# Queries and keys turned and copied in halves, finer VectorE steps, a new step order and 38 dummy matmuls instead of 113

**Profile.** The page is one execution under the profiler, slowest core; times in us unless marked ns, Lnnn a source line. Parts: engine busy times, 40 slices in busy tenths (PEclk is TensorE's granted clock), DMA queues, the critical chain, the costliest instruction groups (busy, mean ns, idle before and its releaser), DMA issues.

```text
span 161.4 us, 3267 instructions; the slowest of 8 cores (160.2 to 161.4 us)
## 1 busy us (share of the span) xinstructions
PE 146.2 (91%) x1289; PEld 94.4 (58%) x1289; DVE 117.8 (73%) x257; ACT 92.6 (57%) x197; POOL 35.0 (22%) x68
## 2 busy tenths in 40 slices
PE   6999989979998999998988799979999979998981
PEld 2765645645644464443445565447798958786671
DVE  5078999764799999960046997276849999897773
ACT  2259699986774265799895625622064765506230
POOL 8501010001000104068000000011535734231600
PEclk9999999999999999999999999999999999999999
DMA  5879999810000000000000000000000000000001
GB/s 155 167 211 200 145 191 323 265 63 2 4 0 0 0 4 0 0 6 0 4 0 0 0 4 0 0 4 2 2 0 0 4 0 0 0 4 0 0 0 65
DMA packets 3749, 7.36 MB, mean 46 GB/s; under 512 B 1075, under 2 KB 2323, under 8 KB 3478
## 3 DMA queue, kind: packets, MB, share of 16 engines
q1 hardware_dynamic: 3444, 7.12, 17.8%
q10 hardware_dynamic: 290, 0.04, 0.2%
HBM read 6.89 MB, written 0.26 MB: 44 GB/s over the span
## 4 chain that ended last, share of the span: by engine, by line
PE 57%; DVE 26%; ACT 9%; issue 5%; POOL 2%; DVEq 0%
PE PB L360 15%; PE PB L857 8%; PE PB L583 4%; PE PB L576 4%; PE PB L384 4%; DVE NM L1270 4%; PE PB L733 3%; DVE NM L1356 3%; PE PB L389 2%; DVE PROB L1483 2%; DVE PROB L1479 2%; PE PB L355 2%; PE PB L559 2%; ACT L873 2%; PE PB L679 2%
## 5 line engine op out<-in xcount | busy, mean ns | idle before, releaser
L857 PE MATMUL PB<-OPEN 128*128 128x512 bf16 (+1 forms) x113 | 31.5, 356 | 1.5 <-DVE ONES L1211 1.5
L996 ACT ACTIVATE PROB<-PB 128x512 f32<-128x512 f32 x32 | 17.5, 603 | 4.5 <-PE PB L576 4.5
L1356 DVE TENSOR_REDUCE NM<-PB 128x4 f32<-128x1024 f32 x16 | 18.6, 1217 | 0.2 <-PE PB L559 0.2
L1148 POOL TENSOR_TENSOR RSTD<-VE,NHALF 128x1 f32<-128x1 f32 x6 | 3.5, 581 | 67.7 <-DVE VE L1239 64.2
L857 PEld LDWEIGHTS PB<-OPEN 128*128 128x128 bf16 x113 | 9.9, 100 | 11.9 <-issue 8.1
L866 ACT ACTIVATE PB<-M 128x512 f32<-128x512 f32 (+1 forms) x18 | 14.0, 789 | 2.6 <-PE PB L396 2.3
L1483 DVE TENSOR_TENSOR_SCAN PROB<-WS,PROB 128x512 f32<-128x512 f32 x8 | 11.5, 1440 | 0.3
L866 ACT ACTIVATE OTT<-PB 128x512 f32<-128x512 f32 (+1 forms) x16 | 8.2, 518 | 5.1 <-PE PB L679 1.7
L866 ACT ACTIVATE QN<-PB 128x512 f16<-128x512 f32 (+1 forms) x10 | 5.9, 593 | 7.9 <-PE PB L363 3.9
L944 ACT ACTIVATE PROB<-PB 128x512 f32<-128x512 f32 x16 | 9.3, 591 | 2.0 <-PE PB L466 1.8
L360 PE MATMUL PB<-PROB,W 128*128 128x128 f32 (+2 forms) x72 | 10.3, 282 | 0.1
(11 more groups left out here) (229 smaller groups left out, 314.8 us busy)
## 6 DMA issues: line engine op xcount, KB each, us to landing
W<-in_wall SPq DMA_DIRECT2D x1, 2272.0 KB
W<-in_wall SPq DMA_DIRECT2D x1, 1024.0 KB, 13.0
SEL<-in_sel SPq DMA_DIRECT2D x1, 640.0 KB
XC<-in_xc_in SPq DMA_DIRECT2D x2, 256.0 KB, 8.1
FQ<-in_first_q SPq DMA_DIRECT2D x1, 384.0 KB, 3.1
FKV<-in_first_kv SPq DMA_DIRECT2D x1, 256.0 KB, 3.8
M<-in_masks SPq DMA_DIRECT2D x2, 128.0 KB, 6.1
CXT<-in_turned SPq DMA_DIRECT2D x1, 256.0 KB, 6.3
```

The lines of the kernel that those rows point to most:

```text
L857: mm(free, OPEN[:, 0:P], OPEN[:, 0:free.shape[-1]], start=True, stop=True)
L996: act.activation(PROB[:, c, u % 8, :], bank(u % 2), ACT.Exp).then_inc(sem["exp_done1"], 1)
L1356: dve.tensor_reduce(NM[:, c, 16 * a + 8 * p:16 * a + 8 * p + 8].rearrange("p (t u) -> p u t", u=4)[:, j0:j0 + 2, :], pair(2 * (n % 2)).rea ...
```

**Starting point.**

| | before |
|---|---|
| median of 3 runs | 163.16 us (162.75 to 163.21) |
| span of the profiled execution, slowest core | 161.4 us |
| spans of the 8 cores | 160.2 to 161.4 us |
| mean granted TensorE clock, 8 cores | 0.998 to 1.000 |
| TensorE (PE) busy | 146.2 us, 91% |
| VectorE (DVE) busy | 117.8 us, 73% |
| ScalarE (ACT) busy | 92.6 us, 57% |
| GpSimd (POOL) busy | 35.0 us, 22% |

**Reference program.**

```python
# L0: grouped-query attention, 32 heads of 8, 8 key/value heads
scores = einsum('bkgld,bksd->bkgls', x @ Wq + bq, ctx @ Wk + bk) / sqrt(8) + mask
x = layernorm(softmax(scores) @ v @ Wo + bo + x) * gamma + beta
# L1: 16 heads, channels as sequence; mean and deviation under the attention
attn = softmax(where(kv_mask, q @ k / sqrt(16), -inf))
mean, std = attn @ v, sqrt(relu(attn @ (v * v) - mean**2))
x = (instance_norm(x) * std + mean) * mask
# L2: 16 heads, keys from layernorm(ctx)
x = x + tanh(gate) * (softmax(where(mask, q @ k / 4, -inf)) @ v) @ Wo.T
# L3: token shift, five mixed projections r k v w g, then a recurrence over time
for t in range(L):
    out[t] = r[t] @ (u * k[t] v[t]^T + s);  s = k[t] v[t]^T + w[t] * s
x = x + groupnorm(out) * g @ Wo.T
x = x + sigmoid(xr @ Wr.T) * (relu(xk @ Wk.T)**2 @ Wv.T)
```

**Modification.** The turned queries and keys of layer 0, the queries of layer 1 and 2, and the queries with maxima are turned in two groups of four transposes, mostly into two banks, each with its own semaphore step and its own 128 x 512 copy. The score matmuls wait for the half they read. VectorE's `then` now ends a step between the two instructions of a dependent pair, so that the other lane's instructions can be put there. Each of the four row-maximum units of layer 0 begins with a matmul of zeros added to its bank. The orders of all four engines are new, and TensorE's holds 38 "w" instead of 113. A few waits change places.

```diff
-    "pe": "10wwwwwwwww00wwww001001w01ww0ww0ww100101wwwwww01wwww00w1w0ww0ww001010000ww1w0w1100010110101100101w110www10www101w001110w1ww0w1w1ww100w1ww1w0w0wwww100w1wwww001001w0w10w0100w10w0w10www11010110ww1111w01111100111110w1ww110w00w10w10w1wwww10w10w0w1001w0101101ww1101ww0ww0100000101100011101001011010001100001ww1ww0110110w11110w1ww11w0w01w0010011111",
-    "act": "0001010001001001001100010010110011001101111111110000000000010000011110110111101111111001010111000001110111001010000000101101110111001111000001011111",
-    "pool": "010101100100001111000111000011101",
-    "dve": "00000100100101000110011001011110110010100010000100101101010111111111110001010100101011110010011010001100011000010100111101101011010111100101101",
...
+    "pe": "0wwwwwww00010101010www0101010010100010000101000100110w00011011001101001101110w1001110101010100w1001wwww1000101001000100110001www11wwwww101www1111101111100111111101010ww000101w0100101000110110111w10ww1010000010001001101100110011110000011001111101001111w1011www0100111",
+    "act": "0010100001100001001100100001101010100111111011111000000000000000101111110111101111111001010111000000111110100100001001001011111010101111001011",
+    "pool": "010110010100000111001111001",
+    "dve": "00000000011010110100000101001010010010011101111001111001000100110000010001100111110101001001111111111111110000000011110110011000010101111100110000010100111100010100110001110100001100101011011010101101010000011111001101011101011101011001111",
...
+        ZERO = sb("ZERO", [P, P], BF16)
...
+        HALVES = (range(4), range(4, 8))
+        EVENS = ((0, 1, 4, 5), (2, 3, 6, 7))
...
-                def turn_packed(k, src):
+                def turn_packed(k, src, half=None, parts=HALVES):
                     dst = bank(k).bitcast(F16)
-                    for n in range(8):
+                    for n in range(8) if half is None else parts[half]:
                         last = pe.transpose(dst[:, P * n:P * n + P], src[:, P * n:P * n + P], IDH[:, :])
                     return last
...
+                def add_nothing(dst):
+
+                    mm(dst, ZERO[:, :], OPEN[:, :], start=False, stop=False, skip_group_check=True)
...
-                turn_packed(0, flat(QN0[:, c, :, :])).then_inc(sem["qt0_t"], 1)
+                for half in range(2):
+                    turn_packed((2, 0)[half], flat(QN0[:, c, :, :]), half).then_inc(sem["qt0_t"], 1)
                 yield bank(1)
                 pe.wait_ge(sem["lo0"], at("lo0", 2))
-                open_banks(2, 3).then_inc(sem["opened"], 1)
-                turn_packed(1, KN0[:, c, :, :, :].rearrange("p a g b -> p (a g b)")).then_inc(sem["kt0_t"], 1)
-                yield
-
-                pe.wait_ge(sem["qt0_sb"], at("qt0_sb", 1))
-                pe.wait_ge(sem["kt0_sb"], at("kt0_sb", 1))
-                open_banks(0, 1).then_inc(sem["opened"], 1)
-                yield
+                for half in range(2):
+                    turn_packed((3, 1)[half], KN0[:, c, :, :, :].rearrange("p a g b -> p (a g b)"), half).then_inc(sem["kt0_t"], 1)
+                yield
+
+                for half in range(2):
+                    pe.wait_ge(sem["kt0_sb"], at("kt0_sb", half + 1))
+                    pe.wait_ge(sem["qt0_sb"], at("qt0_sb", half + 1))
+                    open_banks(2 - 2 * half, 3 - 2 * half).then_inc(sem["opened"], 1)
+                    yield
 
...
+                    add_nothing(bank(2 - 2 * (n % 2)))
...
-                turn_packed(0, flat(QN1[:, c, :, :])).then_inc(sem["qt1_t"], 1)
+                for half in range(2):
+                    turn_packed((0, 2)[half], flat(QN1[:, c, :, :]), half).then_inc(sem["qt1_t"], 1)
                 yield bank(1)
 
                 K1 = 3 * HD1 + 1
-                pe.wait_ge(sem["qt1_sb"], at("qt1_sb", 1))
                 for n in range(8):
                     a, j0, p = n // 4, 2 * ((n // 2) % 2), n % 2
                     if n == 1:
                         pe.wait_ge(sem["kt2_sb"], at("kt2_sb", 1))
+                    if n < 2:
+                        pe.wait_ge(sem["qt1_sb"], at("qt1_sb", n + 1))
                     if n >= 2:
...
-                turn_packed(2, flat(QN1[:, c, :, :])).then_inc(sem["m1_t"], 1)
+                for half in range(2):
+                    turn_packed((2, 3)[half], flat(QN1[:, c, :, :]), half, EVENS).then_inc(sem["m1_t"], 1)
...
-                turn_packed(0, flat(QN2[:, c, :, :])).then_inc(sem["qt2_t"], 1)
-                yield bank(1)
+                for half in range(2):
+                    turn_packed(half, flat(QN2[:, c, :, :]), half).then_inc(sem["qt2_t"], 1)
+                yield
                 K2 = 3 * HD2 + 1
-                pe.wait_ge(sem["qt2_sb"], at("qt2_sb", 1))
-                pe.wait_ge(sem["x2_sb"], at("x2_sb", 1))
                 for tg in range(2):
+                    pe.wait_ge(sem["qt2_sb"], at("qt2_sb", tg + 1))
+                    if tg == 0:
+                        pe.wait_ge(sem["x2_sb"], at("x2_sb", 1))
                     for k in range(4):
                         for r in range(2):
                             rows_ = slice(QB2 * r, QB2 * r + K2)
                             last = mm(bank(2 - 2 * tg + r)[:, P * k:P * k + P], QT[rows_, c, 4 * tg + k, :], KT[rows_, c, 4 * tg + k, :],
                                       start=True, stop=True)
                     last.then_inc(sem["max_scores2"], 1)
-                yield
+                    yield
                 pe.wait_ge(sem["max_read2"], at("max_read2", 1))
                 yield bank(2)
...
+                def given(instruction):
+                    instruction.then_inc(sem["dve"], 1)
+                    return own("dve")
+
                 def then(instruction):
-
-                    instruction.then_inc(sem["dve"], 1)
-                    dve.wait_ge(sem["dve"], own("dve"))
+                    n = given(instruction)
+                    yield
+                    dve.wait_ge(sem["dve"], n)
 
                 def stats(src, st, mv, ve, eps, done):
-                    then(dve.bn_stats(st, src))
+                    yield from then(dve.bn_stats(st, src))
                     dve.memset(IDLE_DVE[:, 0:1], 0.0)
-                    then(dve.bn_aggr(mv, st))
+                    yield from then(dve.bn_aggr(mv, st))
...
-                dve.wait_ge(sem["qt0_t"], at("qt0_t", 1))
-                dve.tensor_copy(flat(QT[:, c, :, :]), bank(0).bitcast(F16)).then_inc(sem["qt0_sb"], 1)
-                yield
-                dve.wait_ge(sem["kt0_t"], at("kt0_t", 1))
-                dve.tensor_copy(flat(KT[:, c, :, :]), bank(1).bitcast(F16)).then_inc(sem["kt0_sb"], 1)
+                def copy_half(tile, k, half, ready, done, turned=None):
+                    dve.wait_ge(sem[ready], at(ready, turned or half + 1))
+                    dve.tensor_copy(flat(tile[:, c, 4 * half:4 * half + 4, :]), bank(k).bitcast(F16)[:, 4 * P * half:4 * P * half + 4 * P]).then_inc(sem[done], 1)
+
+                copy_half(QT, 2, 0, "qt0_t", "qt0_sb")
+                yield
+                copy_half(KT, 3, 0, "kt0_t", "kt0_sb")
+                yield
+                copy_half(QT, 0, 1, "qt0_t", "qt0_sb")
+                yield
+                copy_half(KT, 1, 1, "kt0_t", "kt0_sb")
                 yield
 
...
                 ts(part(0), NM[:, c, :], 1.0 / M0_UNIT, None, ALU.mult).then_inc(sem["m_split"], 1)
+                yield
                 dve.wait_ge(sem["m_split"], own("m_split"))
                 stt(NR[:, c, :], NM[:, c, :], 1.0 / M0_UNIT, part(0), ALU.mult, ALU.subtract).then_inc(sem["m_split"], 1)
+                yield
                 dve.wait_ge(sem["m_split"], own("m_split"))
                 dve.tensor_copy(part(1), NR[:, c, :]).then_inc(sem["m_split"], 1)
+                yield
                 dve.wait_ge(sem["m_split"], own("m_split"))
                 tt(part(2), NR[:, c, :], part(1), ALU.subtract).then_inc(sem["nm0"], 1)
                 yield
...
+                for k in range(2):
+                    dve.wait_ge(sem["m1_t"], at("m1_t", k + 1))
+                    dve.tensor_copy(QT[:, c].rearrange("p (a t) q -> p a (t q)", a=2)[:, :, D * k:D * k + D],
+                                    bank(2 + k).bitcast(F16).rearrange("p (a x) -> p a x", a=2)[:, :, D * k:D * k + D]).then_inc(sem["m1_sb"], 1)
+                    yield
...
-                then(stt(XH[:, c, :], XH[:, c, :], MV[:, c, 0:1], BCR[:, BC["gamma0"], :], ALU.subtract, ALU.mult))
+                n = given(stt(XH[:, c, :], XH[:, c, :], MV[:, c, 0:1], BCR[:, BC["gamma0"], :], ALU.subtract, ALU.mult))
+                yield
                 dve.wait_ge(sem["rstd0"], at("rstd0", 1))
+                dve.wait_ge(sem["dve"], n)
```

More of the change, by code:

```diff
@@ L452, in sequence @@
                 pe.wait_ge(sem["nm0"], at("nm0", 1))
-                turn_packed(2, flat(QN0[:, c, :, :])).then_inc(sem["m0_t"], 1)
+                for half in range(2):
+                    last = turn_packed(2, flat(QN0[:, c, :, :]), half)
```

(112 more changed lines are left out.)

19 lines of the change are left out of this document (5 added, 14 removed), and 12 rows, old and new, of the table SIGNALS.

**Outcome.** The edit cost 0.86% of the run time.

| | before | after |
|---|---|---|
| median, same chip | 163.18 us (5 runs) | 164.27 us (5 runs) |
| ratio, 95% interval | | 1.0086 [1.0061, 1.0111] |
| span of the profiled execution, slowest core | 161.4 us | 162.3 us |
| spans of the cores | 160.2 to 161.4 us | 159.5 to 162.3 us |
| mean granted clock of the cores | 0.998 to 1.000 | 0.947 to 0.968 |

A forecast was written before the change was run, and what follows sets the result against it. The last-ending chain was taken to run mostly over TensorE, with VectorE also full around 60 to 70 us. Dummies, halves, steps and costs gave 163.16 - 3 - 1.4 - 0.4 + 1.4 = 159.8 us, 8 in 10 between 156.5 and 164.5.

The forecast's parts named there:

- the removed dummies: TensorE's chain: 75 of 113 dummies go, 6 of 9 us after the opening ones, about half real: 3 us saved.
- The opening dummies: Start of the chain, 3.99 of its 13 us of dummies: only pass time until first weights land, removal gives nothing.
- The other side: TensorE gaps drop the clock to 1.2 GHz in some stages: 12 us of stretches, 6 us more, 166 us; slower 0.20.
- Halved turns and copies: Turn, copy and scores in series: halves save 0.4 us at each of seven places, 2.8 us, half on the path: 1.4 us.
- Steps between dependent VectorE pairs: Where VectorE is full, the steps fill gaps of some 0.1 us between dependent instructions: 0.4 us saved.
- Costs of 1.4 us for more copies and zero matmuls: Fixed cost of about fourteen more copies, plus eight zero matmuls near 0.3 us each while waiting for VectorE's maxima: 1.4 us added.

**Why the prediction was wrong.**

Predicted were 159.8 us, faster; measured were 164.27 us, 1.1 us slower. The main cause is TensorE's granted clock. The change left 38 of 113 dummy matmuls; the clock, 1.00 throughout before, fell to 1.2 GHz for some 17 us of the slowest cores' 162.3 us. With 51 dummies put back at TensorE's waits (one of these waits moved a step earlier) and nothing of the new order, steps or halves undone, the clock stayed at 0.997 or more on every core and the kernel took 161.08 us, ratio 0.9878 [0.9847, 0.9909] to the kernel before.

- **The step that failed: the prediction booked the removed dummies as 3 us saved and put their effect on the clock at nothing in its sum.** It took 13 us of the chain as dummies, let 6 us go, and called half of that real. The lower clock, which the sum left out, cost the slowest cores an estimated 6.5 us of span, more than all the gains together. With 75 dummies taken from the old kernel, everything else as it was, the time rose from 163.18 to 173.67 us and the mean clock fell to 0.90 or 0.91 on most cores. The 3 us themselves are not refuted. The cores that kept the clock ended on average at 157.2 us with 56 dummies, 158.2 us with 67, 158.7 us with 89 and 160.0 us with 100, so that dummies do take time; where they were put differed too, so that this is no price of one dummy.
- **The opening dummies, which the prediction said cost nothing, cost a little.** With nine of them the first projection began at 5.0 to 5.3 us on the eight cores and never waited for its weights; with seven it began at 4.3 to 5.2 us and waited for the load on two cores only, 0.48 and 0.78 us. How much of this reaches the end was not run apart.
- **The other side was named, and given 0.20.** That TensorE has real gaps with so few dummies and that the clock falls to 1.2 GHz in some stages is what happened. The prediction gave it 12 us at half clock, 6 us lost and 166 us. Measured were 17.2 us at half clock, at 0.38 us for each, which makes the 6.5 us. That the loss came out near 6 us is in part luck: the length was put too short and the price of a microsecond, 0.5 us, too high. The gain under it was larger than the prediction thought: 5.0 us for 3.4 us, by the line drawn through the changed kernel's cores, and 3.6 us on the cores that kept the clock with 56 dummies. A clock of 1.00 with dummies in nearly every stretch does not say what it is without them, so the rows of before gave no reason to give the fall so little.
- **Halved turns and copies, 1.4 us for seven places a lane: of the right size or too small.** Copying whole again at the four places of layers 1 and 2, at full clock, cost about 1.5 us of span. The three places of layer 0 were not run apart. They gain less than they could: the first bank opening waits for the third of four half copies, since the keys' count begins behind both counts of the queries in the code; in the trace after the change the opening at 17.32 us follows the third copy, which ended at 17.26 us, while the second had ended at 16.93 us.
- **Steps between dependent VectorE pairs, 0.4 us, and the new order.** They were not run apart. At full clock the change is worth about 5.0 us by the line through its cores, of which the halves of two layers are about 1.5 us; how the rest divides between order, steps and the dummies' own time stays open.
- **Costs of 1.4 us for more copies and zero matmuls.** A half copy takes 0.415 us and a whole one 0.69 us, so that 14 more copies are 14 x (2 x 0.415 - 0.69) = 2.0 us of VectorE, which was yet busy 1.7 us less in all (116.1 for 117.8 us). No run isolates the zero matmuls.
- **The time is that of the worst core.** With 29 dummies put back, six of eight cores kept the clock and ended at 157.7 to 158.6 us, and yet the kernel took 163.93 us, slower than before, because one core had a single hole from 73 to 83 us and ended at 162.0 us. A mean over cores would have called that kernel a success.

The Trainium skill, "TensorE: Matmul & The Clock Gate", section "Part 1: The HAM clock gate", says that "the default state is throttled, and activity releases the throttle". The runs agree: taking 75 dummies out of the old kernel lowered the mean clock of most cores from 1.00 to 0.90 or 0.91.

**What to carry to other kernels.**

Treat filler matmuls as part of the clock and not only as work to be saved: before any are taken out, price the stretch at half clock and expect the price on the slowest core of the eight. Put them where TensorE waits anyway, and check on a trace that the engine behind it does not start later: here 33 more of them around 59 to 94 us cost 2 us and 22 of these under 1 us, and both held the clock. Read the spans of the cores by their clocks; cores that kept it show what a change is worth. Here they ended 2.6 us and 3.6 us under a typical core of the kernel before (with 29 and with 18 dummies put back), in kernels whose time had moved by less than one.

**What the runs showed of the hardware that was not expected.**

- The cores run the same program and lose the clock at different places. In the profiled execution after the change core 5 had its hole from 25 to 35 us and none at 50 us; core 7 had a short one from 18.3 to 21.7 us and a second around 50 to 55 us (0.50). With 29 dummies more one core of eight had a mean of 0.968 in each execution, not always the same one.
- No long idle time was needed, and the longest gap need not be the one that counts. On the slowest core the longest gap ahead of the first fall was 1.16 us, with TensorE busy for 1.25 to 2.00 us of each 2 us from 20 to 26 us. All eight cores had this gap. Core 7 lost the clock before it, at 18.3 us, with no gap over 0.48 us in the 9 us ahead of that, and kept it through the gap (columns as above):

```profile
18.00:19.00 1.00, 0.96 (x3) 0.76 (x4) 1.00 (x1) 0.34 (x2) 0.00 (x0) 0.63 0.97 118
...
24.00:25.00 1.00, 0.10 (x6) 0.00 (x0) 1.00 (x5) 0.97 (x3) 0.00 (x0) 1.00 1.02 318
```

- TensorE being busy again did not bring the clock back at once: on the slowest core it was busy for 2.00 of each 2 us from 28 us on, and the clock stayed at half until 34.8 us. What exactly decides on a fall or a return, these runs do not show.
- A microsecond at half clock cost 0.3 to 0.4 us of span, less than the 0.5 us that it would be if matmuls at half speed were the whole of it. Over both holes of the changed kernel it was 0.38 us. The single one at 73 to 83 us, mean 0.968 over 162.0 us or 10.4 us at half clock, cost 4.0 us, also 0.38; the one from 65 to 82 us in the kernel with whole copies, 17.2 us, cost 7.1 us, 0.42 each; in the old kernel with 75 dummies out, 0.900 over 171.4 us is 34 us at half clock and 10.6 us more than a typical core of the kernel before, 0.31 each, the work of the 75 dummies taken off included.
